# One-core transformer block: six-combination self-attention operands kept in memory, loads and later blocks reordered

### What does this kernel compute?

```python
h = _ln(x) * (1 + sc_msa) + sh_msa
h = _self_attn(h, ...)        # roll by -64, windows of 128, 16 heads of 16, roll back, @ w_so + b_so
x = x + h * g_msa
h = _ln(x) * (1 + sc_mca) + sh_mca
h = _topk_cross_attn(h, context, ...)   # q = h @ w_q + b_q; 16 best keys of 1601 per query and head
x = x + h * g_mca
h = _ln(x) * (1 + sc_mlp) + sh_mlp
h = _swiglu(h, ...)
x = x + h * g_mlp
```

### What was edited?

Queries and keys of the self-attention are written to memory as all six row groups in the order (pair and row, combination, column), and one transfer loads K and one loads Q. There are six sets of buffers, and the load of group g+6 is issued once the shifted products of group g are done, ahead of that group's output store. GpSimd makes most of the constant rows between groups. The two bias rows (value biases through the output weights) are made in step 8 instead of before step 0. The bias additions to x go between the last four groups on GpSimd, and a quotient into the next block. The weights of the output block are loaded at the start of the self-attention and stay. In the output block the projection of batch b+1 goes ahead of the queries of batch b.

```diff
-        qs_d = nc.dram_tensor("qs_d", [PARTS, HD, U, L], BF16)
-        ks_d = nc.dram_tensor("ks_d", [PARTS, HD, U, L], BF16)
+        qs_d = nc.dram_tensor("qs_d", [U * HD, COMBO, L], BF16)
+        ks_d = nc.dram_tensor("ks_d", [U * HD, COMBO, L], BF16)
         vs_d = nc.dram_tensor("vs_d", [U, P, NT * HD], F32)
         qc_d = nc.dram_tensor("qc_d", [PARTS, U * HD, L], BF16)
...
-        def self_rows(dram, a, b, chunk):
-
-            return dram[a, :, bass.ds(b * HEADS + chunk * (P // HD), P // HD), :].rearrange("d u l -> u d l")
+        def split_sync_six(sp, t, b, J, j, dram, chunk, up):
+            sp.wait_ge(t["part3"], at(J * b + j + 1))
+            sp.sem_inc(s_held, 1)
+
+            for c, m, a in combinations(up):
+                sp.dma_start(dram[b * C + chunk * P:b * C + (chunk + 1) * P, c:c + m, :],
+                             t["Pt"][(J * b + j) % NPT][:, a:a + m, :]).then_inc(t["parted"][(J * b + j) % NPT], 16)
 
...
+                        split_sync_six(sp, f, b, J, j, qs_d if isq[j] else ks_d, j % KC, isq[j])
                     sp.wait_ge(s_vc, at(NV * (b + 1)))
...
                for b in range(B)]
+        wm2 = sbuf(top, "wm2", [P, HC, C])
+        wco = sbuf(top, "wco", [P, KC, C])
+        bq = sbuf(top, "bq", [P, KC])
+        wso, wq = wm2[:, 0:KC, :], wm2[:, KC:2 * KC, :]
+        s_wq = sem(top, "s_wq")
         s_den, s_dsum, s_inv, s_rec, s_oU, s_oR, s_divided = (sem(top, n) for n in (
             "s_den", "s_dsum", "s_inv", "s_rec", "s_oU", "s_oR", "s_divided"))
 
...
-            LOADS = 7
-            NS = 4
+            LOADS = 3
+            NS = 6
+            GB = HEADS // G
+            ROWS_AT = 2 * GB
...
-            wo = [sbuf(s, f"wo{z}", [P, KC, C]) for z in range(2)]
+            wo = [wso, wco]
...
                 def load(g, k):
-                    for dst, src, up in ((K[k], ks_d, False), (Q[k], qs_d, True)):
-                        for c, m, a in combinations(up):
-                            sp.dma_start(dst[c * HD:(c + m) * HD, :].rearrange("r (u l) -> r u l", l=L),
-                                         src[a:a + m, :, bass.ds(g * G, G), :].rearrange("a d u l -> (a d) u l")
-                                         ).then_inc(s_ld[k], 16)
+                    for dst, src in ((K[k], ks_d), (Q[k], qs_d)):
+                        sp.dma_start(dst[0:KROWS, :].rearrange("r (u l) -> r u l", l=L),
+                                     src[g * G * HD:(g + 1) * G * HD, :, :].rearrange("(u d) c l -> (d c) u l", d=HD)
+                                     ).then_inc(s_ld[k], 16)
                     sp.dma_start(V[k][:, :, :], vs_d[bass.ds(g * G, G), :, :].rearrange("u p n -> p u n")
                                  ).then_inc(s_ld[k], 16)
 
                 def body(g, k, i, left):
-                    b = i - 1
-                    if k == 0 and i:
+                    b = g // GB - 1
+                    if left == NS:
+                        sp.wait_ge(s_b, at(G * (g + 1)))
+                        sp.wait_ge(s_vo, at(g + 1))
+                        sp.sem_inc(s_held, 1)
+                        load(g + NS, k)
+                    if g % GB == 0 and g:
                         for y in range(2):
-                            sp.wait_ge(s_st[y], at(16 * (HEADS // G // 2) * i))
+                            sp.wait_ge(s_st[y], at(16 * (GB // 2) * (b + 1)))
                         sp.wait_ge(s_divided, at(b))
                         sp.sem_inc(s_held, 1)
-                        fetch_denominators(sp, den[:, 0, :], os_d[b * HEADS:i * HEADS, 1, 0, :])
+                        fetch_denominators(sp, den[:, 0, :], os_d[b * HEADS:(b + 1) * HEADS, 1, 0, :])
                         fetch_sums(sp, oU, os_d[:, 0, :, :], b * HEADS, s_oU)
                     sp.wait_ge(s_ol, at(g + 1))
                     sp.sem_inc(s_held, 1)
                     sp.dma_start(os_d[g * G:(g + 1) * G, :, :, :].rearrange("u z d l -> (u z d) l"), OL[g % 2][:, :]
                                  ).then_inc(s_st[g % 2], 16)
-                    if left == NS:
-                        load(g + NS, k)
-                    if k == 1 and i:
+                    if g % GB == 1 and g > GB:
                         store_inverses(sp, b)
-                    if k == 2 and i:
+                    if g % GB == 2 and g > GB:
                         fetch_inverses(sp, b)
-                    if i == 2:
-                        load_keys(sp, k, k)
+                    if 2 * GB <= g < 3 * GB:
+                        load_keys(sp, g - 2 * GB, g - 2 * GB)
 
...
+                sp.dma_start(wq[:, :, :], w_q.rearrange("(k p) n -> p k n", p=P)).then_inc(s_wq, 16)
+                sp.dma_start(bq[:, :], column(b_q), allow_slow_non_contiguous=True).then_inc(s_wq, 16)
                 groups(sp, body)
...
+                    if i:
+                        pool.wait_ge(s_pv, at(g - NS + 1))
...
                 def body(g, k, i, left):
                     front(g, k, i, left)
-                    if i == 1:
-                        nc.gpsimd.memset(VX[k][:, :, HD:2 * HD], 1.0).then_inc(s_minus, 1)
-                        pool.wait_ge(s_minus, at(2 * k + 1))
-                        nc.gpsimd.memset(KX[k][KROWS:P, :], -1.0).then_inc(s_minus, 1)
-                        pool.wait_ge(s_minus, at(2 * k + 2))
-                    if k == 1 and i >= 2:
-                        quotient(i - 2)
-
-                pool.wait_ge(s_set, at(2 * NS))
+                    if g < NS - 2:
+                        pool.wait_ge(s_chain, at(4 * (g + 1)))
+                        nc.gpsimd.memset(K[g + 2][KROWS:P, :], -1.0).then_inc(s_kset, 1)
+                        pool.wait_ge(s_kset, at(g + 1))
+                    if GB <= g < 2 * GB:
+                        n = g - GB
+                        nc.gpsimd.memset(VX[n][:, :, HD:2 * HD], 1.0).then_inc(s_minus, 1)
+                        pool.wait_ge(s_minus, at(2 * n + 1))
+                        nc.gpsimd.memset(KX[n][KROWS:P, :], -1.0).then_inc(s_minus, 1)
+                        pool.wait_ge(s_minus, at(2 * n + 2))
+                    if g % GB == 1 and g >= 2 * GB:
+                        quotient(g // GB - 2)
+                    if g >= 3 * GB:
+                        pool.wait_ge(s_br, at(2))
+                        add_bias(pool, gb, g - 3 * GB, 0)
+
+                for k in range(NS):
+                    nc.gpsimd.memset(VO[k][:, :, HD:2 * HD], 1.0).then_inc(s_vone, 1)
                 groups(pool, body)
-                quotient(B - 2)
                 pool.wait_ge(s_minus, at(2 * SLOTS))
-                pool.wait_ge(s_br, at(2))
-                for b in range(B):
-                    add_bias(pool, gb, b, 0)
...
             def _(dve):
-                for k in range(NS):
+                for k in range(2):
                     nc.vector.memset(K[k][KROWS:P, :], -1.0).then_inc(s_set, 1)
-                    nc.vector.memset(VO[k][:, :, HD:2 * HD], 1.0).then_inc(s_set, 1)
...
                         front(g + 2, k % 2)
+                    if g == ROWS_AT:
+                        dve.wait_ge(s_bo, at(1))
+                        for z in range(2):
+                            nc.vector.tensor_copy(bs[z][:, :], psO[0][0:1, z * C:(z + 1) * C]).then_inc(s_bs, 1)
                     if left:
                         maxima_into_q(g + 1, (k + 1) % NS)
-                    if k == 1 and i:
-                        dve.wait_ge(s_den, at(16 * i))
+                    if g == ROWS_AT:
+                        dve.wait_ge(s_bb, at(1))
+                        for z in range(2):
+                            nc.vector.tensor_copy(brow[z][:, :], psO[0][:, z * C:(z + 1) * C]).then_inc(s_br, 1)
+                    if g % GB == 1 and g > GB:
+                        dve.wait_ge(s_den, at(16 * (g // GB)))
                         dve.sem_inc(s_held, 1)
                         nc.vector.reciprocal(rec[:, :], den[:, 0, :]).then_inc(s_inv, 1)
...
                         pe.wait_ge(s_qb, at(g + 1))
+                        if g < 2:
+                            pe.wait_ge(s_set, at(g + 1))
+                        elif g < NS:
+                            pe.wait_ge(s_kset, at(g - 1))
...
+                    if g == 0:
+                        pe.wait_ge(s_vone, at(NS))
+                    if g == ROWS_AT:
+                        pe.wait_ge(s_br, at(2))
...
+                        if j == 1 and g == ROWS_AT:
+                            bias_rows()
                     if left:
                         maxima(g + 1, k + 1)
...
-                pe.wait_ge(s_set, at(2 * NS))
+                    if g == ROWS_AT:
+                        spread_rows()
+
+                def bias_rows():
+                    pe.wait_ge(s_wo, at(96))
+                    pe.wait_ge(s_ol, at(ROWS_AT - 1))
+                    for z in range(2):
+                        ps = psO[0][0:1, z * C:(z + 1) * C]
```

(95 more changed lines are left out.)

### Where does the old version spend its time?

The page is one execution under the profiler, slowest core; times in us unless marked ns, Lnnn a source line. Parts: engine busy times, 40 slices in busy tenths (PEclk is TensorE's granted clock), DMA queues, the critical chain, the costliest instruction groups (busy, mean ns, idle before and its releaser), DMA issues. The chain is left out here.

```text
span 1721.0 us, 34504 instructions
## 1 busy us (share of the span) xinstructions
PE 1364.4 (79%) x10454; PEld 752.1 (44%) x10454; DVE 1231.8 (72%) x6065; ACT 1019.9 (59%) x1489; POOL 1028.1 (60%) x986
## 2 busy tenths in 40 slices
PE   5999655452554888888888888888888888879998
PEld 2666334342321444444444444444444444445665
DVE  1677543331465999999999999999999999623332
ACT  1333312221012899999999989999999999721111
POOL 0233212113133888998899898988898989733310
PEclk8999866776675999999999999999999999989999
DMA  5467643562113122222222232222222222022100
GB/s 173 147 199 199 174 106 101 128 147 76 42 49 108 25 54 55 55 56 56 56 59 57 66 97 52 54 57 56 56 56 56 58 50 55 28 104 78 36 13 13
DMA packets 220945, 133.72 MB, mean 78 GB/s; under 512 B 147383, under 2 KB 193085, under 8 KB 220221
## 3 DMA queue, kind: packets, MB, share of 16 engines
q1 hardware_dynamic: 220734, 131.31, 28.6%
HBM read 79.75 MB, written 51.52 MB: 76 GB/s over the span
## 5 line engine op out<-in xcount | busy, mean ns | idle before, releaser
L1120 DVE MAX8 cand<-S 128x8 f32<-128x101 f32 (+1 forms) x4096 | 763.6, 250 | 18.9 <-ACT S L1230 9.2
L1248 ACT ACTIVATE W<-psB 128x512 f32<-128x512 f32 (+1 forms) x832 | 468.7, 641 | 72.1 <-PE psB L1321 70.5
L1079 POOL TENSOR_SCALAR N<-S,next 128x1601 bf16<-128x1601 f32 x256 | 411.4, 1607 | 41.1 <-DVE next L1141 21.4
L1083 POOL TENSOR_SCALAR N<-N 128x1601 bf16<-128x1601 bf16 x256 | 390.4, 1525 | 49.2 <-POOL N L1079 36.0
L1230 ACT COPY S<-psS 128x1601 f32<-128x1601 f32 x256 | 390.2, 1524 | 38.5 <-PE psS L1296 27.6
L1318 PE MATMUL psB<-Q,KX 99*128 99x512 bf16 (+1 forms) x832 | 320.9, 386 | 30.6 <-POOL N L1083 24.4
L1321 PE MATMUL psB<-negbig,N 128*128 128x128 bf16 (+1 forms) x3328 | 323.4, 219 | 0.0
L1296 PE MATMUL psS<-KX,Q 96*128 96x512 bf16 (+1 forms) x1024 | 222.8, 341 | 110.8 <-ACT S L1230 96.9
L1321 PEld LDWEIGHTS psB<-negbig,N 128*128 128x128 bf16 (+1 forms) x3328 | 260.0, 99 | 100.0 <-issue 1.9
L1334 PE MATMUL psO<-W,VX 128*32 128x512 f32 x1536 | 205.4, 607 | 0.7 <-ACT W L1248 0.7
L1296 PEld LDWEIGHTS psS<-KX,Q 96*128 96x128 bf16 x1024 | 84.9, 99 | 201.0 <-ACT S L1230 119.8
(11 more groups left out here) (127 smaller groups left out, 1808.4 us busy)
## 6 DMA issues: line engine op xcount, KB each, us to landing
oc_d<-OL SPq DMA_DIRECT2D x64, 256.0 KB, 6.2
KX<-kc_d SPq DMA_DIRECT2D x64, 150.1 KB
kc_d<-Pt SPq DMA_DIRECT2D x72, 128.0 KB
vc_d<-vhc SPq DMA_DIRECT2D x4, 1664.0 KB, 6.9
VX<-vc_d SPq DMA_DIRECT2D x64, 104.0 KB
KX<-kc_d SPq DMA_DIRECT2D x64, 100.1 KB
cs<-in_ctx_dram SPq DMA_DIRECT2D x4, 1536.0 KB
odd<-oc_d SPq DMA_DIRECT2D x22, 256.0 KB
```

Source lines behind the costliest of these rows:

```text
L1079: nc.gpsimd.tensor_scalar(N[r][w][:, 0:LC], S[r][w][:, 0:LC], -1.0, next8[r][:, w, 7:8], ALU.mult, ALU.add).then_inc(s_half, 1)
L1083: nc.gpsimd.tensor_scalar(N[r][w][:, 0:LC], N[r][w][:, 0:LC], FAR, 0.0, ALU.min, ALU.max).then_inc(s_pick, 1)
L1120: run = nc.vector.max(cand[:, w, 8 * c:8 * c + 8], S[r][w][:, c * RUN:min(LC, (c + 1) * RUN)])
L1248: nc.scalar.activation(W[0:rows[kt], slot(k, kt), :], psB[bank(k, j)][0:rows[kt], :], ACT.Exp).then_inc(s_e, 1)
```

### How long did it take before?

| | value |
|---|---|
| median of 3 runs | 1723.94 us |
| the profiled execution | 1722.82 us |
| its span in the trace | 1721.0 us |
| TensorE matmul busy | 1364.4 us (79%) |
| VectorE busy | 1231.8 us (72%) |
| ScalarE busy | 1019.9 us (59%) |
| GpSimd busy | 1028.1 us (60%) |
| memory read, written | 79.75 MB, 51.52 MB |
| mean granted TensorE clock | 0.914 |

### What did the forecast say?

The prediction took the self-attention's late load as the limit: TensorE waits 12 times, 52.5 us in all. Terms of -43, -13, -23, -12 and +9 sum to -82 us, giving 1642 us, range 1620 to 1668.

### What happened to the run time?

Change in run time: -7.4%.

The changed kernel takes 1597.96 us (median of four runs, 1594.46 to 1600.63), before 1723.6: 126 us less, a ratio of 0.9259, 95% interval 0.922 to 0.9299.

The account below looks back on a forecast made before the run.

Parts of the forecast that it names:

- Loads asked for earlier: Self-attention: loads ahead of the output store, with two more buffers, remove most of 52.5 us of TensorE waits; -43 us.
- at 7 us a group ... I take -43: Self-attention: groups fall from 10.3 to about 7 us without the wait, needing about 190 GB/s from the queues; -43 us.
- Bias rows (value biases through the output weights) no longer ahead of step 0, with shorter memsets: Before the first shifted product: bias rows move into the stage, costing about 4 back; shorter memsets give 3; -13 us.
- Weights of the output block resident, bias additions in mid-stage: End of self-attention: VectorE's 31.4 us wait for weights, loaded after GpSimd's quotient and four bias additions, shrinks; -23 us.
- Output block, one batch ahead: Output and query stage: outputs run one batch ahead of queries; -12 us.
- three batches are each about 4 us shorter: Output and query stage: the size given for outputs one batch ahead, making -12 us in all.
- Twice the rows written in the projection: Projection: six rows written for three, 6 MB more; 7 us at the block's end and 2 earlier; +9 us.
- The 215 GB/s taken as the queues' pace: Projection's end: rate assumed for writing the last batch's 1.5 MB, giving 7 us of the +9.
- The strongest rival: Loads in 1 KB pieces halve queue rate: group about 13 us, projection tail doubles, 1750 us; slower by over 1%: 0.03.

### Why was the prediction right in direction and too high in time?

The main cause of the outcome is that TensorE no longer waits for a group's load in the self-attention. The load had been asked for behind the output store of the group four earlier, and its round trip set the step: 11.9 us a step before, 5.38 in the undisturbed part after. With four buffers and the late request put back, the stage's shifted products spanned 166.3 us in place of 99.9, and the kernel took 1668.9 us (one run) in place of 1598.0, although the new layout and the three large loads stayed. With the seven small loads put back and the lead kept, it took 1606.9. Either half of the lead gave most of it: the stage spanned 114.5 us with four buffers and the early request, and 104.0 with six buffers and the late one.

Point by point (forecast, then measured between the landmarks of the two traces):

- Loads asked for earlier: -43 us, measured -66 (62.1 us less in the steps, with the bias rows' 3.5 us inside them). This is the step that failed, "at 7 us a group ... I take -43". The 7 us are the old step less its wait, so they keep the old clock, and some of the gain was taken off for the queues. The 52.5 us of waits went entirely, in place of most of them. The idle stretches had also lowered TensorE's clock: in the steps the granted clock was 0.72 on average, between its levels of 1.2 and 2.4 GHz, and became 0.88 (1.00 in the middle), and the same matmuls were busy 22.7 us less. An undisturbed step came to 5.38 us, not 7, and the queues carried it at 247 GB/s. That the waits themselves cost clock was shown on the old kernel: with matmuls that add no result put into the waits the clock rose from 0.69 to 1.00 in the middle of the stage, a step fell from 11.9 to 10.45 us, and the kernel took 1713.2 us for 1724.2.
- The Trainium skill, "TensorE: Matmul & The Clock Gate", section "HAM oscillation — how this bites in real kernels", describes a loop that waits for a transfer in each round and starts each round on the slow clock; in its example the matmul work of a round is shorter than the wait. The trace agrees with the slow start: the first four score matmuls after a wait take 0.61 us, in the changed kernel 0.39. Here it happened although a step had 6.7 us of matmuls (107.4 us in 16 steps) for 4.4 us of waiting (52.5 us in 12 waits).
- Bias rows (value biases through the output weights) no longer ahead of step 0, with shorter memsets: -13 net of their cost in mid-stage, measured -11.5 (15.0 us earlier, and the step that holds them 8.86 us for 5.38).
- Weights of the output block resident, bias additions in mid-stage: -23, measured -19.9.
- Output block, one batch ahead: -12, measured -25.1; the second term that was mis-sized, and the step was "three batches are each about 4 us shorter". With the old order put back the block took 93.6 us in place of 68.4, and the kernel 1627.3. VectorE's work now fills three quarters of the block (52.8 us in 69), before little over half (51.0 in 94).
- Twice the rows written in the projection: +9, measured +1.5. The 215 GB/s taken as the queues' pace was no limit: the old kernel's queues were busy 0.79 of the time at 227 GB/s, and they moved 265 in the same block after.
- The strongest rival, that pieces of 1 KB make the queues move half as much: they did not. The full queues moved 247 GB/s with pieces of 1 KB and 250 with those of 4 KB and seven loads.

The forecast terms sum to -82 us and the measured ones to -121; behind the output block 1.6 more are gained. The forecast was 43 us too small a gain in three terms (23 and 13 us in the two that failed, 7.5 in the projection) and 5 us too large a gain in two (bias rows and weights). Undoing the lead gave back 71 of the 126 us, undoing the output block's order 29. No run undid the moves of the bias rows and of the weights, so their shares rest on the landmarks.

Merging transfers, the most visible part of the change, did little. The Trainium skill, "DMA: Bandwidth & Descriptors", section "Anatomy of one DMA — SWDGE (gpsimd) path", gives one transfer a fixed cost of about 2 us beside its bytes, for the GpSimd path; no run here shows it, as SyncE issues these loads. The small loads here land after 3.1 to 3.6 us at the median, but six of them overlap, so without the lead three large ones came only 0.3 us sooner (6.7 us for 7.0 from the store's issue to the first score, means of 12 steps).

One wait of TensorE is new and is left. GpSimd stands before a quotient for its inverses, and the maxima of the next group come behind it in its order. It stood so before too (17.4 us in two waits, now 18.3), but TensorE did not wait for it then:

```profile
298.74 0.23 POOL L676 TENSOR_TENSOR mp<-r,mp 128x16 bf16<-128x16 f32 x1
310.12 2.34 POOL L785 TENSOR_TENSOR wm<-oU,oR 128x1024 f32<-128x1024 f32 x1 [11.16 <-issue]
```

SyncE's issues in the same stretch:

```profile
299.60 0.58 SPq L657 DMA_DIRECT2D VX<-vc_d  x1
300.30 3.43 SPq L745 DMA_DIRECT2D os_d<-OL  x1
303.84 1.87 SPq L449 DMA_DIRECT2D oR<-rec_d  x2
```

The inverses are asked for only at 303.84, behind a store whose issue took 3.43 us. TensorE waits 9.6 us for it. That a later place for this quotient would give them back is argued, not tried. Open too is where the last 9 us lie: the kernel with seven loads and the one with six buffers and the late request each take 9 us more than the changed kernel by the medians, but the profiled spans show only 4.5 and 1.1, as the changed kernel's profiled run is the slowest of its four and each of theirs the fastest.

### What carries over to other kernels?

Where an engine waits for a load in every step, take the round trip from request to first use and ask for the load that much ahead, by an earlier place in the issuing order or by more buffers, before merging transfers. Leave room in it, for a transfer lands later when the queues are fuller (here 7.1 us for 3.9). When forecasting what such waits are worth on TensorE, take the step's matmuls from rows at the full clock (here 22.7 us came on top of 52.5). Do not take the rate that queues show while they are under-used for the rate that they can reach.

### What did the runs show of the hardware?

- With idle stretches of 3.3 to 5.2 us in 12 of the 16 steps the granted clock was 0.69 in the middle of the stage; 14 matmuls that added no result, put ahead of each such wait, brought it to 1.00 and made the whole kernel 0.6% faster.
- The queues ran full (share 1.04 and 1.05) at 250 and 247 GB/s, and TensorE still waited for no load. Late in the stage single issues of SyncE took 3.4 to 4.2 us, where one usually took 0.3 to 0.5; a stretch with 4.2 had a queue share of only 0.45, so what held them is open.
- From 270 to 300 us the clock was 1.00 in the changed kernel and 0.89 in the three that had only part of the lead or of the layout. All four have the step of 8.9 us at the bias rows there, in which TensorE has work. The three others each have a wait that the changed kernel lacks: 3.7 us for a load at 271 us (four buffers), 2.3 us for VectorE at 265 (seven loads), 1.2 us for GpSimd at 282 (late request). Within some 4 us of each, four score or shifted matmuls took 0.61 us in place of 0.40. That the wait is the reason is argued, not tried.
